# A routed feed-forward kernel: last phase's tiles in two classes, first results loaded between the last two tile loads

### Which function is being tuned?

```python
x = _layernorm(x + attn(x))                 # recurrence, gelu MLP
xf = x.reshape(-1, 128)
probs = softmax(xf @ Wg)                    # Wg: 128 x 8
weights, indices = top_k(probs, 2)          # two experts per token
cw = zeros((T, E)).at[arange(T)[:, None], indices].set(weights)
for e in range(8):                          # H = 512
    h = gelu(xf @ W1[e] + b1[e], approximate=False)
    out = out + (h @ W2[e] + b2[e]) * cw[:, e:e+1]
x = _layernorm(x + out)
```

### What was edited?

The tiles of the last phase are listed in two classes. The first has, for each expert, the tiles up to the one with its last row of groups 0 to 2; the second has the rest. At most 23 tiles (`DONE`) hold every row of groups 0 to 2, so tiles 23 to 28 hold rows of the last group alone. Chunks 0 to 5, which are groups 0 to 2, are loaded once tiles 0 to 22 are back: chunks 0 and 1 ahead of the load of the last tile, 2 to 5 behind it. Chunks 6 and 7 wait for the rest. On GpSimd the norm of chunk 0 stands ahead of the sends of the last tile. The final sums and the results are written over the loaded data, so that a chunk waits for no buffer.

```diff
+    DONE = (pairs[-2] + E * (SLOTS - 1)) // SLOTS
...
+        def r3(c):
+            return y01(c)[:, 1]
+
+        def res(c):
+            return y01(c)[:, 0]
...
+        def back(g):
+            return g // GROUP if g < kept else (3 if g < DONE else 4)
...
-                for g in range(begins[n], ends[n]):
+                for g in range(begins[n], min(ends[n], MT - 1)):
                     load(g, g % 2)
...
+            ready = GC * (NG - 1)
             for i in range(3):
                 sp.wait_ge(returned[i], 16 * SQ * GROUP)
-            sp.wait_ge(returned[3], 16 * SQ * YO)
-            for c in range(NCH):
+            sp.wait_ge(returned[3], 16 * SQ * (DONE - kept))
+            for c in range(2):
+                results(c)
+            load(MT - 1, (MT - 1) % 2)
+            for c in range(2, ready):
+                results(c)
+            sp.wait_ge(returned[4], 16 * SQ * (MT - DONE))
+            for c in range(ready, NCH):
                 results(c)
...
-            for g in range(MT):
+            for g in range(MT - 1):
                 send_back(g)
...
-            for c in range(NCH):
-                final_norm(c, c % FB)
+            final_norm(0)
+            send_back(MT - 1)
+            for c in range(1, NCH):
+                final_norm(c)
...
+            def route_last_tiles():
+                n = PHASES - 1
+                a, b = begins[n], ends[n]
+                M, J = b - a, 2 * E
...
+                whole, base = taken[:, n + 1:n + 3, :], taken[:, n:n + 2, :]
+                link(dve.tensor_tensor(whole, filled[:, NG - 1:NG + 1, :], filled[:, 0:1, :].to_broadcast([P, 2, E]), ALU.subtract))
...
+                link(dve.tensor_tensor(cmp2[:, 0:M, :], jio[:, 0, 0:M].rearrange("p (m a) -> p m a", a=1).to_broadcast([P, M, J]),
+                                       tl2[:, 1:2, :].to_broadcast([P, M, J]), ALU.is_ge))
...
-                route_tiles(PHASES - 1)
+                route_last_tiles()
...
-            late_from = 4
+            early_ones = GC * (NG - 1)
             for c in range(NCH):
-                final_sum(c, c % FB)
-                if c > late_from:
-                    final_aggregate(c - 1, (c - 1) % FB)
-                final_stats(c, c % FB)
-                if c < late_from or c == NCH - 1:
-                    final_aggregate(c, c % FB)
+                if c == 0 or c >= early_ones:
+                    final_sum(c)
+                final_stats(c)
+                if c + 1 < early_ones:
+                    final_sum(c + 1)
+                final_aggregate(c)
```

More of the change, by code:

```diff
@@ L51 @@
 PIECES = (0, 6, 10, 13, 16)
-FB = 4
 YO = 20
@@ L131, in build @@
         late = sb("late", [P, 4 * CHUNK])
-        early = sb("early", [P, max(4 * P + 2 * NS + S, 2 * GT * (2 * E + 1) + 2 * MMAX * E)])
+        early = sb("early", [P, max(4 * P + 2 * NS + S, 2 * GT * (2 * E + 1) + 4 * MMAX * E)])
         steps = early[:, 4 * P + 2 * NS:4 * P + 2 * NS + S]
@@ L192, in build @@
         filled = sb("filled", [P, NG + 1, E])
-        taken = sb("taken", [P, PHASES, E])
+        taken = sb("taken", [P, PHASES + 2, E])
         tl = sb("tl", [P, 8, E])
+        tl2 = sb("tl2", [P, 5, 2 * E])
         origin = sb("origin", [P, 2, E + 1])
+        origin2 = sb("origin2", [P, 2, 2 * E + 1])
         at = 2 * n + 2 * GT * (E + 1)
         cmp, cmpd = (early[:, at + i * MMAX * E:at + (i + 1) * MMAX * E].rearrange("p (m e) -> p m e", e=E) for i in range(2))
-        ej, rj = sb("ej", [P, MMAX]), sb("rj", [P, MMAX])
+        cmp2, cmpd2 = (early[:, at + 2 * i * MMAX * E:at + 2 * (i + 1) * MMAX * E].rearrange("p (m j) -> p m j", j=2 * E) for i in range(2))
+        ej, rj, oj = sb("ej", [P, MMAX]), sb("rj", [P, MMAX]), sb("oj", [P, MMAX])
         experts = sb("experts", [P, MT], I32)
@@ L213, in build @@
         sent = rows[:, 1].rearrange("p t r -> p (t r)")
+        LOW = (NCH - NCH // 2) * 2 * CHUNK
+        assert YO * SLOTS - LOW >= (MT - YO) * SLOTS
         def both_results(c):
-            home, at = (sent, c) if c < NCH // 2 else (work, c - NCH // 2)
-            return home[:, 2 * at * CHUNK:2 * (at + 1) * CHUNK]
+            home, at = (sent, 2 * c * CHUNK) if c < NCH // 2 else (work, YO * SLOTS - LOW + 2 * (c - NCH // 2) * CHUNK)
+            return home[:, at:at + 2 * CHUNK]
         def y01(c):
             return both_results(c).rearrange("p (q k d) -> p k q d", k=2, d=D)
[L222 to L227, removed]
+        def r3(c):
+            return y01(c)[:, 1]
+        def res(c):
+            return y01(c)[:, 0]
+        FQ = NCH * QT
+        f_st6 = early[:, 0:6 * FQ].rearrange("p (c q n) -> p c q n", c=NCH, q=QT)
+        f_mv = early[:, 6 * FQ:8 * FQ].rearrange("p (c q n) -> p c q n", c=NCH, q=QT)
+        f_var, f_nmean, f_rstd, f_nmr = (early[:, n * FQ:(n + 1) * FQ].rearrange("p (c q) -> p c q", c=NCH) for n in range(8, 12))
         SUM_PS = [bank[i] for i in (1, 2, 0, 3, 4, 7)]
@@ L251, in build @@
         dispatched = [sem(f"dispatched{i}") for i in range(NG)]
-        returned = [sem(f"returned{i}") for i in range(4)]
+        returned = [sem(f"returned{i}") for i in range(5)]
+        def back(g):
+            return g // GROUP if g < kept else (3 if g < DONE else 4)
         y_loaded = [sem(f"y_loaded{i}") for i in range(NCH)]
@@ L376, in _ @@
                     sp.wait_ge(sm["f_res_last"], 1)
-                sp.dma_start(out_t[c], res[:, c]).then_inc(stored, 16)
+                sp.dma_start(out_t[c], res(c)).then_inc(stored, 16)
             sp.wait_ge(stored, 16 * NCH)
@@ L418, in _ @@
                 pool.iota(origin[:, k, :], [[CAP, E + 1]], base=0, channel_multiplier=0, allow_small_or_imprecise_dtypes=True)
+                pool.iota(origin2[:, k, 0:2 * E], [[0, 2], [CAP, E]], base=0, channel_multiplier=0, allow_small_or_imprecise_dtypes=True)
+                pool.memset(origin2[:, k, 2 * E:2 * E + 1], float(ZROW))
             pool.iota(dump[:], [[P, MT * SQ]], base=0, channel_multiplier=1, allow_small_or_imprecise_dtypes=True)
@@ L454, in send_back @@
                     pool.indirect_dma_start(out=results_d, out_offset=bass.IndirectOffsetOnAxis(ap=dest[:, SQ * g + q:SQ * g + q + 1], axis=0),
-                                            in_=yo[:, g % YO, q, :], in_offset=None).then_inc(returned[min(g // GROUP, 3)], 16)
+                                            in_=yo[:, g % YO, q, :], in_offset=None).then_inc(returned[back(g)], 16)
             for c in range(NCH + 2):
@@ L468, in _, with final_norm @@
                 dispatch(NG - 1, half)
-            for g in range(MT):
-                send_back(g)
[L472 to L480, removed]
-            for c in range(NCH):
-                final_norm(c, c % FB)
+            def final_norm(c):
+                pool.wait_ge(sm["f_mv"], QT * c + QT)
+                pool.tensor_tensor(f_var[:, c], f_mv[:, c, :, 1], epss[:, 4:8], ALU.add).then_inc(sm["f_ve"], 1)
+                pool.tensor_tensor(f_nmean[:, c], f_mv[:, c, :, 0], minus[:], ALU.mult)
+                pool.wait_ge(sm["f_ve"], c + 1)
+                pool.tensor_tensor(f_rstd[:, c], f_var[:, c], mhalves[:], ALU.pow).then_inc(sm["f_rstd"], 1)
+                pool.wait_ge(sm["f_rstd"], c + 1)
+                pool.tensor_tensor(f_nmr[:, c], f_nmean[:, c], f_rstd[:, c], ALU.mult).then_inc(sm["f_nmr"], 1)
+            for g in range(MT - 1):
+                send_back(g)
+            final_norm(0)
+            send_back(MT - 1)
+            for c in range(1, NCH):
+                final_norm(c)
         @block.scalar
@@ L611, in _, with final_apply @@
                                  **{YO + 1 + GROUP * i: sent_back(i) for i in range(3)}})
-            def final_apply(c, k):
+            def final_apply(c):
                 act.wait_ge(sm["f_nmr"], c + 1)
                 for q in range(QT if c < NCH - 1 else QT // 2):
-                    last = act.activation(res[:, c, q, :], r3[:, k, q, :], ACT.Identity, bias=f_nmr[:, k, q:q + 1], scale=f_rstd[:, k, q:q + 1])
+                    last = act.activation(res(c)[:, q, :], r3(c)[:, q, :], ACT.Identity, bias=f_nmr[:, c, q:q + 1], scale=f_rstd[:, c, q:q + 1])
                 last.then_inc(sm["f_res"], 1)
             for c in range(NCH):
-                final_apply(c, c % FB)
+                final_apply(c)
         @block.vector
@@ L834, in route_tiles @@
                 a, b = begins[n], ends[n]
-                M, tail = b - a, n == PHASES - 1
+                M = b - a
                 total, whole, left, upto, under, moved, step_e, use = (tl[:, i, :] for i in range(8))
                 link(dve.tensor_tensor(total, filled[:, n + 2, :], filled[:, 0, :], ALU.subtract))
-                link(dve.tensor_scalar(whole, total, 1.0 / SLOTS, (1 if tail else -1) * (SLOTS - 1) / 2 / SLOTS, ALU.mult, ALU.add))
+                link(dve.tensor_scalar(whole, total, 1.0 / SLOTS, -(SLOTS - 1) / 2 / SLOTS, ALU.mult, ALU.add))
```

(56 more changed lines are left out.)

### What does the profiler show before the change?

One profiled execution on the slowest core, in us unless ns is written; L12 is line 12 of the kernel. 1 busy time (PEld: TensorE's weight loads), 2 busy tenths in 40 slices (PEclk: granted clock), 3 DMA queues, 4 the chain that ended last, 5 costly groups with the idle time before them and its releaser, 6 DMA issues.

```text
span 385.0 us, 5368 instructions
## 1 busy us (share of the span) xinstructions
PE 275.6 (72%) x1329; PEld 225.6 (59%) x1329; DVE 278.8 (72%) x791; ACT 233.1 (61%) x498; POOL 226.1 (59%) x281
## 2 busy tenths in 40 slices
PE   1467998699867739339643039999999999962940
PEld 1234776377535429239533029999999999941410
DVE  2999889999984978409931027999999999930680
ACT  2406665577753756508731037999999999950461
POOL 4888156638867767710677724666666766671460
PEclk9999999789979968958986558999999999995885
DMA  3633203101101122120222213222222222115732
GB/s 103 197 95 115 78 1 109 56 0 49 43 28 48 43 69 64 42 56 22 58 88 99 95 63 104 84 83 86 82 85 81 68 84 83 61 43 207 282 103 82
DMA packets 27189, 31.19 MB, mean 81 GB/s; under 512 B 4632, under 2 KB 22560, under 8 KB 27160
## 3 DMA queue, kind: packets, MB, share of 16 engines
q1 hardware_dynamic: 22328, 20.89, 18.0%
q0 software_dynamic: 4832, 9.97, 7.7%
HBM read 16.99 MB, written 13.86 MB: 80 GB/s over the span
## 4 chain that ended last, share of the span: by engine, by line
DVE 41%; issue 20%; PE 15%; POOL 9%; DMA 5%; ACT 4%; DVEq 1%; another core or an unknown queue 1%; SPq 1%; ACTq 0%; POOLq 0%
DVE h_l L928 8%; DVE wuse L891 7%; POOL slots_d L448 5%; DVE h_h L924 4%; PE bank L1028 3%; PE bank L1030 3%; PE bank L1029 3%; DVE work L693 2%; DVE h_l L697 2%; POOL results_d L454 2%; PE bank L1170 2%; PE bank L1178 1%; ACT fw L616 1%; DVE xt_l L914 1%; DMA late<-slots_d 1%
## 5 line engine op out<-in xcount | busy, mean ns | idle before, releaser
L454 POOL DMA_INDIRECT results_d<-work,dest x87 | 88.7, 1019 | 54.6 <-ACT work L590 34.1
L448 POOL DMA_INDIRECT slots_d<-rows,slot_i x64 | 66.6, 1040 | 38.6 <-DVE rows L830 19.4
L574 ACT ACTIVATE h<-bank,buse 128x384 f32<-128x384 f32 x116 | 67.8, 584 | 32.8 <-issue 21.5
L928 DVE TENSOR_TENSOR h_l<-h,h_h 128x384 fp32r<-128x384 f32 x116 | 64.5, 556 | 27.4 <-ACT h_h L579 23.6
L1028 PE MATMUL bank<-h_h,wuse 128*128 128x384 f32 (+1 forms) x148 | 60.5, 409 | 3.9 <-DVE h_l L697 1.6
L1028 PE MATMUL bank<-xt_h,wuse 128*128 128x384 f32 x116 | 42.2, 364 | 26.1 <-issue 20.2
L1029 PE MATMUL bank<-h_l,wuse 128*128 128x384 f32 (+1 forms) x148 | 53.3, 360 | 0.0
L1030 PE MATMUL bank<-h_h,wuse 128*128 128x384 f32 (+1 forms) x148 | 53.2, 360 | 0.0
L520 ACT ACTIVATE h<-bank 128x512 f32<-128x512 f32 x32 | 19.0, 595 | 38.3 <-DVE h_l L697 18.8
L891 DVE CAST wuse<-fw 128x1024 fp32r x58 | 40.0, 691 | 1.4 <-issue 1.4
L1029 PE MATMUL bank<-xt_l,wuse 128*128 128x384 f32 x116 | 40.8, 352 | 0.0
(11 more groups left out here) (213 smaller groups left out, 610.4 us busy)
## 6 DMA issues: line engine op xcount, KB each, us to landing
late<-slots_d SPq DMA_DIRECT2D x29, 195.0 KB
late<-in_L_ffn_W_dram SPq DMA_DIRECT2D x16, 256.0 KB, 2.8
work<-in_L_attn_x3d_dram SPq DMA_DIRECT2D x8, 256.0 KB, 3.3
rows<-results_d SPq DMA_DIRECT2D x4, 512.0 KB, 5.1
work<-results_d SPq DMA_DIRECT2D x4, 512.0 KB, 8.5
out_dram<-fw SPq DMA_DIRECT2D x8, 256.0 KB, 2.3
slots_d<-zeros SPq DMA_DIRECT2D x9, 195.0 KB, 4.1
results_d<-work,dest POOLq DMA_INDIRECT x87
```

The lines of the kernel that those rows point to most:

```text
L448: pool.indirect_dma_start(out=slots_d, out_offset=bass.IndirectOffsetOnAxis(ap=slot_i[:, k, i:i + 1], axis=0), in_=rows[:, k, i, :], in_of ...
L454: pool.indirect_dma_start(out=results_d, out_offset=bass.IndirectOffsetOnAxis(ap=dest[:, SQ * g + q:SQ * g + q + 1], axis=0), in_=yo[:, g ...
L574: act.activation(h32[:, b % 2, 0:SLOTS], H_PS[b % 2][:, 0:SLOTS], ACT.Gelu, bias=buse[:, k, b:b + 1]).then_inc(sm["gelu_b"], 1)
L928: dve.tensor_tensor(ht_l[b], h32[:, b % 2, 0:SLOTS], ht_h[b].bitcast(F32), ALU.subtract).then_inc(sm["hbl_ready"], 1)
```

### What were the times without the change?

| | |
|---|---|
| time, median of 3 runs | 372.06 us (370.76 to 372.7) |
| span of the profiled execution | 385.0 us |
| PE busy | 275.6 us (72%) |
| VectorE busy | 278.8 us (72%) |
| ScalarE busy | 233.1 us (61%) |
| GpSimd busy | 226.1 us (59%) |
| mean granted TensorE clock | 0.878 |
| chain that ended last | DVE 41%, issue 20%, PE 15%, POOL 9%, DMA 5%, ACT 4% |
| result loads, 8 of 512 KB | issued from 350.13 us on |

### What was predicted before the run?

The prediction took the tail to bound the kernel: 27 us from first result load to end. Ending near 367 instead of 377.2 saves 10 to 11 us; routing costs up to 1, the last load 0 to 2: 362 us, range 358 to 367.

### Faster or slower?

The edit saved 2.8% of the run time.

| | before | after |
|---|---|---|
| time, median of 4 runs | 371.91 us (370.76 to 372.7) | 361.81 us (359.69 to 364.18) |
| ratio, 95% interval | | 0.9723 [0.9674, 0.9772] |
| span of the profiled execution | 385.0 us | 357.9 us (its own time 359.69) |
| mean granted TensorE clock | 0.878 | 0.905 |

The kernel is faster by 2.8%, 10.1 us. The two spans differ by 27 us, and that is not the change: the trace shown ahead of the prediction holds a stretch of 18 us (206.3 to 224.4) in which TensorE, VectorE and ScalarE all stand still, and only GpSimd works. These are the longest waits of that trace between 204 and 226 us (engine, line, what it waited for: total us, times, longest).

A forecast was written before the change was run, and what follows sets the result against it.

The forecast's parts named there:

- What is left behind the last send: After the last sends end at about 353.1, chunks 6 and 7 are loaded, summed, normed and applied, ending at about 367.
- The last sends end some 4 us later: On GpSimd, chunk 0's norm (1.6 us) precedes the last tile's three sends, which end some 4 us later, at about 353.1.
- The last tile's load costs 0 to 2 us: The last tile's load, now behind two 512 KB loads and a wait for earlier sends, may cost 0 to 2 us.
- What bounds the end: After the last tile's arithmetic the chip has little to do; GpSimd issues the last tile's three sends until 348.8 us.
- Routing up to 1 us: The routing of the last phase works on twice as many columns, which was given up to 1 us.

### Why was the prediction right, and what it had wrong?

The prediction was 362 us, range 358 to 367; the measured time is 361.81 us. The main cause is as forecast. With the change, six of the eight chunks are loaded, and four of them summed, before the last tile's results are back in DRAM, and the stretch from GpSimd's last send to the last applied row falls from 28.3 to 13.8 us. With the result loads and chunk 0's norm put back behind the last sends (and the last tile loaded in its turn), but the tile classes and the new final loop kept, the stretch is 28.7 us again and the time 368.42 us. That the time hit the forecast to 0.2 us is luck: one step failed, and other errors made up for it.

Point by point:

- **What is left behind the last send.** The prediction had the last send end at 353.1 and the kernel at about 367, 13.9 us later. Measured: 13.8.
- **The last sends end some 4 us later.** Measured: 4.0 us (336.31 against 332.30; 6.7 us against a second trace of the kernel before, whose last send ends at 329.59). The size is right by luck. The reason given was chunk 0's norm, which stands ahead of the last tile's sends. The norm itself takes 1.6 us; the sends stopped for 4.4 us there, and for 2.06 and 1.30 us ahead of it, because the last tile was late, and shorter sends took 2.9 us of that back. With the last tile loaded first and the norm still ahead of the sends, GpSimd went on to the norm without a wait, the sends ended at 330.93, and the kernel took 356.54 us.
- **The last tile's load costs 0 to 2 us.** This step failed. TensorE waited 5.55 us for it, and the kernel takes 5.3 us less with that load ahead of the wait (356.54 us). The load now stands behind two result loads, which wait until tile 22's results are back. The trace that the forecast was read from made this wait look short. In it TensorE, VectorE and ScalarE had stood still for 18 us while GpSimd caught up, and tile 22's last send began 6.5 us before the last tile's load:

```profile
319.98 1.06 POOL L454 DMA_INDIRECT results_d<-work,dest  x1 [0.30 <-issue]
```

That load was issued at about 326.5. In a trace of the kernel before that has no such standstill, the last load is out at 301.65 (the end of the second line), and that send begins 6.1 us later:

```profile
307.76 1.04 POOL L454 DMA_INDIRECT results_d<-work,dest  x1 [0.31 <-issue]
210.82 90.83 SPq L343 DMA_DIRECT2D late<-slots_d  x20
```

There GpSimd sends without a pause from the start of the last phase and is still sending 14 us after TensorE is done with the last tile. In the changed kernel tile 22's last send began at 304.71 and landed at 306.93; only then came the two result loads and, at 308.66, the load of the last tile. With that load ahead of the wait it was out by 300.63. This chain of the changed kernel shows it (start us, duration us, what):

```profile
304.71 2.22 DMA results_d<-work,dest
307.02 0.33 SPq L380
...
308.66 5.59 DMA late<-slots_d
314.29 0.90 PE bank L1162 x3
```

- **What bounds the end.** The prediction said that after the last tile's arithmetic GpSimd only has the last tile's three sends to issue. In the kernel before, without the standstill, it still has 11 sends to issue then, and is busy with them for 14 us at 1.26 us each. GpSimd's queue is what ends the tiles, and the late tile cost time through that queue: the queue ran empty, and then the norm, late for the same reason, held it up again. Hence either remedy, an earlier load (356.54 us) or the sends ahead of the norm (356.57 us), gave back about 5 us.
- **Routing up to 1 us.** VectorE's routing of the last phase takes 4.5 us (186.22 to 190.70) in place of 3.8 (184.32 to 188.15). It costs nothing on the path: TensorE then waits 3.84 us for the load of the phase's first tile. With the two tile classes alone the kernel took 367.08 us, where the unchanged kernel, run beside it, took 370.42.

So the sum came out because errors nearly cancel. The late tile cost about 5 us where 0 to 2 were allowed, and the 4 us put down to the norm were mostly part of the same loss, not one beside it. On the other side the two classes by themselves seem to have given up to 3 us, where up to 1 us of cost was allowed. Two sets of runs of one kernel lay 0.6%, some 2 us, apart here, so this last size is uncertain. In the traces with classes GpSimd's 60 sends of the last phase add up to 64.4 to 65.0 us, against 66.6 and 67.8 without; why is open.

### What carries over to other kernels?

When work is moved ahead of the last items of a queue, look at how far that queue is behind, in an execution whose span agrees with the time. A wait for "all but the last few" comes true only when the slowest engine has got there, and whatever is put behind that wait in an in-order queue comes as late. Put the load that the critical engine needs ahead of such a wait, and put nothing that waits for another engine ahead of the last items of the engine that ends the kernel. Compare the span of a profile with the time without it first: here they stood 13 us apart, and the trace held one standstill of 18 us that no other trace has.

### What did the runs show of the hardware?

One execution of the kernel before had 18 us (206.3 to 224.4) in which TensorE, VectorE and ScalarE did nothing and GpSimd went on sending. The profile names no cause, and none of seven other traces, two of the same kernel among them, has it.

GpSimd's sends take 0.96 us each once the other engines are done. While tiles are computed many take longer: in the trace of the unchanged kernel with a span of 368.4 us, 24 of the last phase's 60 take 1.16 to 1.70 us. Of these, 22 lie over one of VectorE's weight casts, as these two sends of the phase before do, and two (at 311.73 and 315.88) do not:

```profile
241.88 0.68 DVE L891 CAST wuse<-fw 128x1024 fp32r x1
242.16 1.23 POOL L454 DMA_INDIRECT results_d<-work,dest  x1 [0.30 <-issue]
...
243.70 1.28 POOL L454 DMA_INDIRECT results_d<-work,dest  x1 [0.30 <-issue]
...
244.06 0.69 DVE L891 CAST wuse<-fw 128x1024 fp32r x1
```

By the Trainium skill, page "SBUF — State Buffer", section "SBUF: two separate sides", a copy of VectorE that uses both port pairs locks GpSimd out, which then can't write the descriptors of its DMAs. The trace agrees in kind, with 0.2 to 0.7 us more for such a send. Whether these casts are copies of that kind, and whether they are the cause, was not tested.

The last tile's load took 5.6 us from issue to TensorE's start when it stood behind 1 MB of result loads (308.66 to 314.29). The Trainium skill, page "DMA: Bandwidth & Descriptors", section "Queues, rings and completion order", says that a DMA engine takes the descriptors of one ring in order. The trace is in keeping with that: the load of the phase's first tile, with no result loads ahead of it, took 2.30 us (211.60 to 213.90). But 1 MB more of result loads went out right behind the last tile's load, from 309.05 on, and no run separates the two.
